# The sixth table of a second product: made from stored input rows in the last upward hop, not behind the top hop

## The diff under test

The product behind the top hop uses five of the six weight blocks (320 columns in place of 384) and five tables are copied out and stored. The two hidden tiles of a group are stored to a new DRAM table, `hidden_rows`; they rotate over three places in place of two. In the last upward hop the tiles are loaded again in place of table 0, TensorE multiplies them with the sixth block into a PSUM bank, and VectorE adds that bank where it added the loaded table.

```diff
@@ -129,6 +129,7 @@
     turned = dram("turned", ((HOPS - 1) * NG * P, 512))
+    hidden_rows = dram("hidden_rows", (2 * NG * P, 512))
     ytab = [dram(f"y{k}", (RP, D)) for k in range(HOPS + 1)]
@@ -1001,11 +1002,13 @@
             ybuf = [sb(ctx, f"conv_out{i}", [P, HOPS + 1, K8, D]) for i in range(2)]
-
-            y_in = [ybuf[0][:, i, :, :] for i in range(3)]
-            xc_in = [ybuf[0][:, 3 + i, :, :] for i in range(3)]
-            o_buf = [ybuf[1][:, i, :, :] for i in range(3)]
-            v_buf = [ybuf[1][:, 3 + i, :, :] for i in range(2)]
+            hid_more = [y[:, 0].rearrange("p k d -> p (k d)") for y in ybuf]
+            hidden_of = lambda g, a: hid_more[a] if g % 3 == 2 else hid[2 * (g % 3) + a]
+
+            y_in = [ybuf[0][:, 1 + i, :, :] for i in range(3)]
+            xc_in = [ybuf[0][:, 4, :, :], ybuf[0][:, 5, :, :], ybuf[1][:, 4, :, :]]
+            o_buf = [ybuf[1][:, 1 + i, :, :] for i in range(3)]
+            v_buf = [cat[1][:, 0, i, :].rearrange("p (k d) -> p k d", d=D) for i in range(2)]
             q_buf = [cat[0][:, 0, i, :].rearrange("p (k d) -> p k d", d=D) for i in range(2)]
@@ -1074,9 +1077,12 @@
             x_again = [sem(f"x_in{i}", 16 * n) for i, n in enumerate(in_slots(3, lambda g: 1))]
-            y_put = [sem(f"y_stored{i}", 16 * (HOPS + 1) * n) for i, n in enumerate(in_slots(2, lambda g: 1))]
+            y_put = [sem(f"y_stored{i}", 16 * HOPS * n) for i, n in enumerate(in_slots(2, lambda g: 1))]
+            hidden_kept = [sem(f"rows_stored{i}", 16 * 2 * n) for i, n in enumerate(in_slots(3, lambda g: 1))]
+            hidden_got = [sem(f"x_out{i}", 16 * 2 * n) for i, n in enumerate(in_slots(3, lambda g: 1))]
+            late_made = sem("conv_product", NG)
             ups = [Stage(utab[k + 1], RP - 1, found, norm, "up", k) for k in range(HOPS - 1, -1, -1)]
-            y_got = [[sem(f"y_loaded{i}", 16 * n) for i, n in enumerate(in_slots(3, lambda g: 1))] for _ in ups]
+            y_got = [[sem(f"y_loaded{i}", 16 * n) for i, n in enumerate(in_slots(3, lambda g: 1))] for _ in ups[1:]]
             xc_in_got = [sem(f"xc_loaded{i}", 16 * n) for i, n in enumerate(in_slots(3, lambda g: 1))]
@@ -1335,7 +1341,8 @@
-            K6 = HOPS + 1
+            K5 = HOPS
+            late_w = wts["w1cat"][:, 0, :]
             Y_BANKS = (5, 6, 7)
@@ -1373,9 +1380,21 @@
                         conv_moved_out(e, y - 3)
-                    e.matmul(PS[Y_BANKS[y % 3]][:, 0:K6 * D], hid[2 * (g % 2) + k % 2][:, (k // 2) * P:(k // 2 + 1) * P],
-                             wts["w1cat"][:].rearrange("p k m -> p (k m)"), start=True,
+                    e.matmul(PS[Y_BANKS[y % 3]][:, 0:K5 * D], hidden_of(g, k % 2)[:, (k // 2) * P:(k // 2 + 1) * P],
+                             wts["w1cat"][:, 1:HOPS + 1, :].rearrange("p k m -> p (k m)"), start=True,
                              stop=True).then_inc(conv["product"].handle, 1)
+
+            def late_table(g):
+                return PS[g % 3][:, :]
+
+            def late_tensor(e, g):
+                e.wait_ge(*hidden_got[g % 3](16 * 2 * (g // 3 + 1)))
+                if g >= 3:
+                    e.wait_ge(*x1v(7 * (g - 3) + 1))
+                for k in range(K8):
+                    t = e.matmul(late_table(g)[:, k * D:(k + 1) * D], hidden_of(g, k % 2)[:, (k // 2) * P:(k // 2 + 1) * P], late_w,
+                                 start=True, stop=True)
+                t.then_inc(late_made.handle, 1)
@@ -1397,17 +1416,17 @@
                 y = K8 * g + k
-                return (ybuf[g % 2][:, :, k, :], PS[Y_BANKS[y % 3]][:, 0:K6 * D].rearrange("p (k d) -> p k d", d=D))
+                return (ybuf[g % 2][:, 1:HOPS + 1, k, :], PS[Y_BANKS[y % 3]][:, 0:K5 * D].rearrange("p (k d) -> p k d", d=D))
...
             def conv_out_scalar(e, g):
-                e.wait_ge(*y_put[g % 2](16 * K6 * (g // 2)))
+                e.wait_ge(*y_put[g % 2](16 * K5 * (g // 2)))
                 for k in range(0, K8, 2):
...
             def conv_out_vector(e, g):
-                e.wait_ge(*y_put[g % 2](16 * K6 * (g // 2)))
+                e.wait_ge(*y_put[g % 2](16 * K5 * (g // 2)))
                 for k in range(1, K8, 2):
@@ -1417,17 +1436,18 @@
                 e.wait_ge(*conv["mult"](3 * (g + 1)))
-                if g >= 2:
-                    e.wait_ge(*conv["product"](K8 * (g - 1)))
+                if g >= 3:
+                    e.wait_ge(*conv["product"](K8 * (g - 2)))
+                    e.wait_ge(*hidden_kept[g % 3](16 * 2 * (g // 3)))
                 for a in range(2):
-                    e.activation(hid[2 * (g % 2) + a][:, :], PS[2 + a][:, :], ACT.Identity,
+                    e.activation(hidden_of(g, a)[:, :], PS[2 + a][:, :], ACT.Identity,
                                  bias=wts["v_b0"][:, 0:1]).then_inc(conv["biased"].handle, 1)
...
                 for a in range(2):
-                    h = hid[2 * (g % 2) + a][:, :]
+                    h = hidden_of(g, a)[:, :]
                     e.wait_ge(*conv["biased"](2 * g + a + 1))
@@ -1445,11 +1465,11 @@
                 e.wait_ge(*ups[-1].ended(g))
-                e.wait_ge(*y_got[-1][g % 3](16 * (g // 3 + 1)))
+                e.wait_ge(*late_made(g + 1))
                 e.wait_ge(*xc_in_got[g % 3](16 * (g // 3 + 1)))
...
                     e.wait_ge(*ups[-1].added(g - 1))
-                e.tensor_tensor(v, sums[g % 3][:], y_in[g % 3], ALU.add).then_inc(x1v.handle, 1)
+                e.tensor_tensor(v, sums[g % 3][:], late_table(g).rearrange("p (k d) -> p k d", d=D), ALU.add).then_inc(x1v.handle, 1)
                 e.wait_ge(*x1v(n + 1))
@@ -1486,7 +1506,7 @@
                             for i in range(2):
-                                e.wait_ge(*y_put[i](16 * (HOPS + 1) * in_slots(2, lambda g: 1)[i]))
+                                e.wait_ge(*y_put[i](16 * HOPS * in_slots(2, lambda g: 1)[i]))
                         elif before is not None:
@@ -1573,21 +1593,33 @@
                         e.wait_ge(*conv["out_v"](4 * (g + 1)))
-                        for k in range(HOPS + 1):
+                        for k in range(1, HOPS + 1):
                             e.dma_start(columns(ytab[k], g), ybuf[g % 2][:, k, :, :]).then_inc(y_put[g % 2].handle, 16)
...
                         e.wait_ge(*rows_kept[i](16 * len(range(i, HN, 4))))
+                    def hidden_keep(g):
+                        e.wait_ge(*conv["hidden"](2 * g + 2))
+                        for a in range(2):
+                            e.dma_start(hidden_rows[(2 * g + a) * P:(2 * g + a + 1) * P, :], hidden_of(g, a)[:, :]
+                                        ).then_inc(hidden_kept[g % 3].handle, 16)
+
                     cat_load(0)
...
                         cat_load(g)
+                        if g >= 2:
+                            hidden_keep(g - 2)
                         if g >= 3:
                             y_store(g - 3)
+                    hidden_keep(NG - 2)
                     y_store(NG - 3)
                     y_store(NG - 2)
+                    hidden_keep(NG - 1)
                     y_store(NG - 1)
                     for i in range(2):
-                        e.wait_ge(*y_put[i](16 * (HOPS + 1) * in_slots(2, lambda g: 1)[i]))
+                        e.wait_ge(*y_put[i](16 * HOPS * in_slots(2, lambda g: 1)[i]))
+                    for i in range(3):
+                        e.wait_ge(*hidden_kept[i](16 * 2 * in_slots(3, lambda g: 1)[i]))
@@ -1598,8 +1630,12 @@
                                 e.wait_ge(*ups[n - 1].added(NG))
-                            e.dma_start(y_in[g % 3], columns(ytab[st.k], g)).then_inc(y_got[n][g % 3].handle, 16)
-                            if st.k == 0:
+                            if st.k:
+                                e.dma_start(y_in[g % 3], columns(ytab[st.k], g)).then_inc(y_got[n][g % 3].handle, 16)
+                            else:
+                                for a in range(2):
+                                    e.dma_start(hidden_of(g, a)[:, :], hidden_rows[(2 * g + a) * P:(2 * g + a + 1) * P, :]
+                                                ).then_inc(hidden_got[g % 3].handle, 16)
                                 e.dma_start(xc_in[g % 3], columns(xc, g)).then_inc(xc_in_got[g % 3].handle, 16)
@@ -1664,8 +1700,11 @@
                                 steps.to(late(n * NG + g - 0.2))
+                            else:
+                                if g == 0:
+                                    steps.end()
+                                late_tensor(e, g)
                         carry_tensor(e, st, sums[(NG - 1) % 3])
-                    steps.end()
```

## The program it belongs to

```python
def _tag_conv(x, row, col, norm, W, b):
    out = x @ W[0]
    h = x
    for k in range(1, K + 1):
        msg = h[row] * norm[:, None]
        h = jax.ops.segment_sum(msg, col, num_segments=N_NODES)
        out = out + h @ W[k]
    return out + b
...
h = jax.nn.leaky_relu(_tag_conv(x, row, col, norm, W0, b0), negative_slope=0.01)
h = jax.nn.leaky_relu(_tag_conv(h, row, col, norm, W1, b1), negative_slope=0.01)
...
x = _layernorm(x + _L0_gnn_ref(x, edge_index, edge_weight, L0_gnn_W0, L0_gnn_b0, L0_gnn_W1, L0_gnn_b1), axis=-1)
```

## Baseline

| what | before |
|---|---|
| time, median of 3 runs | 9555.23 us (9545.21 to 9563.54) |
| the profiled execution: its time, its span | 9555.64 us, 9553.2 us |
| TensorE, VectorE, ScalarE, GpSimd busy | 60%, 54%, 36%, 68% |
| data moved in the span | 1020.09 MB, mean 107 GB/s |
| top hop (2780 to 3330 us): TensorE, GpSimd busy | 547.90 us, 374.94 us of 550 |

### Profiler output for the unedited kernel

One profiled execution on the slowest core, in us unless ns is written; L12 is line 12 of the kernel. 1 busy time (PEld: TensorE's weight loads), 2 busy tenths in 40 slices (PEclk: granted clock), 3 DMA queues, 4 the chain that ended last, 5 costly groups with the idle time before them and its releaser, 6 DMA issues. The chain is left out here.

```text
span 9553.2 us, 77894 instructions
## 1 busy us (share of the span) xinstructions
PE 5775.6 (60%) x19923; PEld 3103.0 (32%) x19923; DVE 5118.0 (54%) x14388; ACT 3436.1 (36%) x6461; POOL 6487.7 (68%) x6274
## 2 busy tenths in 40 slices
PE   6666465665659956564646200598887976610397
PEld 6523232332325422232322100243334644300264
DVE  4234444444446556565656488544448975520595
ACT  0045344453423334343434111243444753300154
POOL 6667777777777577777777777774770017767477
PEclk7578787787879977787878655799998988855698
DMA  5754332232359833232323222222334542222353
GB/s 140 120 155 118 99 102 94 95 98 86 104 151 261 241 92 99 83 103 85 100 86 101 75 77 81 66 71 55 75 76 126 189 135 72 74 48 52 88 176 118
DMA packets 1079024, 1020.09 MB, mean 107 GB/s; under 512 B 646271, under 2 KB 701965, under 8 KB 1066033
## 3 DMA queue, kind: packets, MB, share of 16 engines
q1 hardware_dynamic: 805822, 882.52, 29.4%
q0 software_dynamic: 200480, 130.29, 7.7%
q10 hardware_dynamic: 72275, 2.32, 0.8%
HBM read 492.60 MB, written 599.31 MB: 114 GB/s over the span
## 5 line engine op out<-in xcount | busy, mean ns | idle before, releaser
L756 POOL DMA_INDIRECT gathered<-u,place_of_source x1564 | 1652.6, 1057 | 513.0 <-issue 475.4
L756 POOL DMA_INDIRECT gathered<-hop,place_of_source x1564 | 1610.9, 1030 | 506.0 <-issue 475.6
L791 DVE TENSOR_TENSOR weighted<-gathered,bank 128x512 f32<-128x512 f32 (+1 forms) x490 | 335.4, 685 | 1578.6 <-DMA gathered<-hop,place_of_source 774.4
L805 DVE SCALAR_TENSOR_TENSOR sums<-sums,same_as_before,weighted 128x64 f32<-128x64 f32 x3510 | 983.4, 280 | 98.4 <-DVE weighted L791 39.9
L756 POOL DMA_INDIRECT gathered<-x,row_of_source x782 | 810.3, 1036 | 297.9 <-issue 232.9
L818 DVE SCALAR_TENSOR_TENSOR first_node_sum<-sums,ends_first,first_node_sum 128x64 f32<-128x64 f32 x2786 | 771.8, 277 | 6.4 <-DVE sums L805 4.9
L519 PE MATMUL bank<-dense_a,center 128*128 128x512 f32 x588 | 426.2, 815 | 415.8 <-DVE dense_a L543 286.7
L519 PE MATMUL bank<-dense_tmp,mean 128*128 128x512 f32 x980 | 539.1, 668 | 43.0 <-ACT dense_tmp L528 41.7
L756 POOL DMA_INDIRECT pair<-h_sage,row_of_source x391 | 405.7, 1038 | 219.4 <-issue 118.2
L2555 POOL DMA_INDIRECT out_dram<-lane_out,node_to_write x392 | 400.3, 1021 | 218.2 <-issue 110.0
L756 POOL DMA_INDIRECT gathered<-y,place_of_source x391 | 405.0, 1036 | 188.1 <-issue 118.9
(11 more groups left out here) (518 smaller groups left out, 14562.2 us busy)
## 6 DMA issues: line engine op xcount, KB each, us to landing
head_sums<-head_sums SPq DMA_DIRECT2D x98, 1024.0 KB, 4.7
y<-conv_out SPq DMA_DIRECT2D x294, 256.0 KB
conv_out<-y SPq DMA_DIRECT2D x245, 256.0 KB, 3.0
hop<-sums SPq DMA_DIRECT2D x196, 256.0 KB
turned<-rows_turned SPq DMA_DIRECT2D x196, 256.0 KB, 2.6
cat<-turned SPq DMA_DIRECT2D x196, 256.0 KB
u<-conv_out SPq DMA_DIRECT2D x196, 256.0 KB
lane_raw<-x SPq DMA_DIRECT2D x196, 256.0 KB, 3.8
```

The source lines that it names most:

```text
L756: return e.indirect_dma_start(out=into, out_offset=None, in_=tab, in_offset=bass.IndirectOffsetOnAxis(ap=index, axis=0), bounds_check=top, ...
L791: e.tensor_tensor(weighted[g % 2][:, 0:n, :], st.rows_of(g), over(st.weight[:, cols], D), ALU.mult).then_inc(st.weighed.handle, 1)
L805: e.scalar_tensor_tensor(s[:, k, :], b, go[:, t:t + 1], m[:, k, :], ALU.mult, ALU.add).then_inc(st.summed.handle, 1)
```

## On the chip

The kernel needs nearly the same time, 0.27% less.

| | before | after |
|---|---|---|
| median time, 17 runs each | 9559.82 us (9545.21 to 9565.33) | 9534.25 us (9526.49 to 9544.12) |
| ratio to before, 95% interval | | 0.9973 (0.9966 to 0.9981) |
| span of the profiled execution | 9553.2 us | 9529.7 us |

What follows compares the result with a forecast made beforehand. The prediction took TensorE to set the top hop's pace and the DMA queues to take over after the change. Some 15 us of 43 remain and the last upward hop adds zero, giving 9540 us, range 9505 to 9582.

Steps and rivals of the forecast that it cites:

- The second product sets the pace of the top hop: Top hop: TensorE, busy for all of 300.00 us, sets the pace; 384 to 320 columns saves 0.87 us a group.
- the forecast's term of 43 us: Top hop: a sixth of an estimated 5.2 us a group, 0.87 us, given back over 49 groups.
- Only some 15 of those 43 us remain, because the DMA queues take over: Top hop: 3.29 MB a group at about 285 GB/s takes 11.5 us, at 297 11.1 us; some 15 us stay.
- the DMA share of 0.96: Top hop, 2900 to 3200 us: DMA engines busy for 0.96 of the time, at a mean of 262 GB/s.
- the best slices (297 GB/s): Top hop: no 7.5 us slice passes 297 GB/s; at that rate a group takes 11.1 us, a gain of 20 us.
- the 28 us that the forecast took off: Top hop: what the DMA queues were expected to take from the 43 us, leaving some 15.
- GpSimd's eight gathers allow 10.8 us a group: Top hop: 224 gathers took 233.2 us and 68.3 us of issue, 10.8 us for eight, nearly allowing the 43 us.
- Nothing happens in the last upward hop: Last upward hop: small products fit behind GpSimd's pace, VectorE's operation is the same, DMA has room; counted as zero.
- the eight small products a group would hide: Last upward hop: TensorE nearly empty (0.69 us of 552); products on tiles loaded two groups ahead fit behind GpSimd's pace.
- The forecast gain of 15 us: Whole kernel: some 15 us left of the top hop's 43, plus zero from the last upward hop.
- The forecast time of 9540 us: Whole kernel: predicted 9540 us, range 9505 to 9582; chances 0.41 faster, 0.33 within 0.2%, 0.26 slower.

## Afterwards

### Why the prediction was right, though three of its steps missed

**The second product sets the pace of the top hop, and cutting a sixth of its columns shortens it: held, and it is the main cause.** Before, TensorE was busy for all of 300 us in the top hop at a granted clock of 1.00. With nothing but the product and its copies narrowed from 384 to 320 columns, the kernel ran at 0.9977 of before (0.9967 to 0.9987), and the products spanned 527.6 us in place of 549.8; the full change has 529.9. A record of the product fell from 486 to 432 ns, and 16 of them are 0.86 us a group, 42 us over 49 groups: the forecast's term of 43 us was sized well. With the copies out of the banks moved ahead, so that they held up little, the narrowing gave 0.79 us a group in the middle of the hop, which points to the product itself and not to its shorter copies.

**Only some 15 of those 43 us remain, because the DMA queues take over: the reason was wrong, and that the amount came near the 20 us measured was luck.** I read the DMA share of 0.96 as nearly full and the best slices (297 GB/s) as a ceiling. With the two hidden tiles stored on top of everything the old kernel did, it moved 308 GB/s at a share of 1.07 and ran at 1.0000 of before (0.9991 to 1.0009), its products spanning 551.4 us in place of 549.8. With those stores left out of the changed kernel, traffic fell from 296 to 248 GB/s and the time stayed (0.9972 against 0.9973), with products of 527.0 us in place of 529.9. The queues cost 3 or 4 us at most on either side, not the 28 us that the forecast took off. The Trainium skill warns of this reading in Perfetto Trace Analysis, Identifying the Most-Contended Engine: for DMA one should not judge by occupancy, "since 16 DMA engines make occupancy misleading"; the 1.07 here agrees with it.

**What held back the other half: TensorE waited for its own banks.** Three banks take the eight products of a group in turn. The copies that free the first two stand in line on ScalarE and VectorE behind the bias and leak of the next hidden tiles, work that does not get shorter. So in the group looked at the fifth product began 3.16 us after the first before and 3.10 us after, and what the first products saved turned into waiting; a group gained 0.48 us in place of 0.86. With the copies moved ahead, the products of the changed kernel spanned 512.3 us. In that order the narrowing is worth 34 us (546.7 us at 384 columns), in the old order 20. The profile of the kernel before had the wait (14.3 and 10.5 us in 300), and the forecast passed it over. It cost less there than it looks: with the copies moved ahead in the old kernel a group fell from 11.46 to 11.24 us, in the changed kernel from 10.99 to 10.45. The Trainium skill, Perfetto Trace Analysis, section Matmuls, asks to rotate through banks so that the evacuation of one overlaps the next group's matmuls; here the rotation was there, and the engine that evacuates was busy elsewhere.

**GpSimd's eight gathers allow 10.8 us a group: too strict.** It stood as a floor that nearly allows the full gain. With the copies first a group took 10.45 us, since the gathers' mean fell from 1049 to 1012 ns. Eight gathers are not a constant. In the changed kernel itself the gathers took 528.0 us from first to last, close to the 529.9 us of the products, but in the 300 us of the top hop no weight load waited for anything but banks (30.6 us) and issue. With the copies first the two are level (513.7 and 512.3 us), and no run separates which sets the pace there.

**Nothing happens in the last upward hop: it gained 5 us, the term that the forecast put at zero.** That the eight small products a group would hide was right: TensorE was busy for 181 of 552 us at a granted clock of 0.50 (the lower of its two levels) and VectorE waited for none of them. But the hop is paced by gathers, and they changed: 539.4 us from first to last before, 534.1 after, at a mean of 1078 and 1065 ns. With the add switched back to an SBUF tile the mean was 1073 ns and the span 537.3 us. So some 3 us come from VectorE reading a bank where it read a second SBUF tile, and the rest of the 5 is not explained. The two together, 20 and 5 us, are the 25.6 us measured within 1 us. The forecast gain of 15 us had the first 5 us too few and the last 5 us missing. The forecast time of 9540 us lies nearer to the measured 9534.25 than that, because it was counted from 9555.23 us, the median of 3 runs of the kernel before, where 17 runs gave 9559.82.

### What to carry to other kernels

Before saying that a transfer limit will eat a gain, look for an engine that waits for a transfer; a DMA share of 0.96 without such a wait was no limit here, and adding the bytes to the old kernel tests it in one run. When a step on the busiest engine gets shorter, look at which of its instructions wait for banks or buffers and what stands ahead of the release on the other engine: what the step saves ahead of such a wait can be given back, as here 0.31 of 0.79 us a group. How long the weight loads wait is no price for it: in the old kernel, with its matmuls busy all the time, taking away 0.95 us of such waits a group gave 0.22. Hence put the copy that frees a bank ahead of work that nobody waits for yet, and look at the first and last group too, where the new order can cost.

### What was not expected of the hardware

The DMA view went past one: 1.06 at 296 GB/s, 1.07 at 308 GB/s, with slices of 357 GB/s. These are packet times summed over 16 engines, so packets overlap. The Trainium skill puts the HBM limit of a core at about 358 GB/s, half of a stack's 716 (DMA: Bandwidth & Descriptors, Specifications). The highest slice here, with one core at work, lies just below it, and no run tried to pass it.

GpSimd's gathers depend on what VectorE does beside them. In the top hop the mean of 391 gathers was 1039 ns before and 1049 after; with the copies ahead of the bias and the leak it was 1012 ns in the old kernel and the same in the changed one:

```profile
L757 POOL DMA_INDIRECT gathered<-hop,place_of_source x391 | 395.8, 1012 | 126.3 <-issue 118.8 <-DMA hop<-sums 7.5
```

Worked out from the start and duration of each gather in the last hop: the add of sums and table overlapped 50 gathers before, 20 of them over 1.1 us; with the table read from a bank, 55 and 8; switched back to SBUF, 61 and 25. VectorE's weighting, which also reads a bank, overlapped 87 gathers before and none of them was over 1.1 us. A gather often overlaps more than one operation, so these counts are a hint and no proof. The Trainium skill (SBUF — State Buffer, SBUF: two separate sides) says that GpSimd and VectorE take a shared port pair as an exclusive lock, among others for a VectorE operation with two SBUF inputs, and then only against a GpSimd operation that reads SBUF. The three adds go that way. The short operations do not show it: VectorE's 128x64 updates of the sums , two SBUF tiles in and 277 ns long, overlapped 145 gathers of that hop before, and none of them was over 1.1 us. That a lock is the cause is not shown. Why the gathers of the top hop grow short when the leak moves behind the copies is open; no run separated it.
